# Stack reads of 72 rows per half of the heads, and another order of the transfers, in a transformer layer with an adapter

**Trace summary.** One profiled execution on the slowest core, in us unless ns is written; L12 is line 12 of the kernel. 1 busy time (PEld: TensorE's weight loads), 2 busy tenths in 40 slices (PEclk: granted clock), 3 DMA queues, 4 the chain that ended last, 5 costly groups with the idle time before them and its releaser, 6 DMA issues.

```text
span 255.2 us, 5815 instructions
## 1 busy us (share of the span) xinstructions
PE 227.1 (89%) x1820; PEld 169.1 (66%) x1820; DVE 207.1 (81%) x902; ACT 187.5 (73%) x410; POOL 86.2 (34%) x116
## 2 busy tenths in 40 slices
PE   0599997979599799999999999999999989998991
PEld 0377665655377577777777867786778667866871
DVE  2577995998559999689688997799778997864996
ACT  2459876976368578987698779877987768678570
POOL 3507032731209803440326033503350530010672
PEclk9999999999689999999999999999999999999998
DMA  4996799977990489669944896489848910000004
GB/s 132 301 384 173 196 241 355 380 266 166 315 366 17 136 211 385 216 168 234 385 154 119 202 384 237 132 161 349 301 134 208 380 43 3 0 4 1 0 27 140
DMA packets 32354, 51.06 MB, mean 200 GB/s; under 512 B 2810, under 2 KB 14491, under 8 KB 31316
## 3 DMA queue, kind: packets, MB, share of 16 engines
q1 hardware_dynamic: 32036, 50.63, 63.6%
q10 hardware_dynamic: 288, 0.07, 0.2%
HBM read 45.41 MB, written 5.28 MB: 199 GB/s over the span
## 4 chain that ended last, share of the span: by engine, by line
PE 57%; DVE 20%; DMA 9%; issue 6%; ACT 2%; SPq 2%; POOL 1%; DVEq 0%; ACTq 0%; POOLq 0%
PE bank L992 17%; PE bank L1080 10%; PE bank L1046 7%; PE bank L1039 6%; DVE F L813 6%; PE bank L1135 5%; DMA F<-in_fside 4%; PE bank L1150 3%; DVE F L825 3%; DMA kparts_dram<-parts 3%; PE bank L1160 1%; DVE u L886 1%; PE bank L1114 1%; DMA kparts_dram<-parts_next 1%; PE bank L1012 1%
## 5 line engine op out<-in xcount | busy, mean ns | idle before, releaser
L813 DVE CUSTOM_DVE_ANT_0 F<-bank,F 128x256 f32<-128x256 f32 x256 | 96.6, 418 | 29.0 <-PE bank L1046 23.8
L550 ACT ACTIVATE PT<-bank 128x512 f32<-128x512 f32 x128 | 73.0, 589 | 18.9 <-PE bank L992 18.1
L992 PE MATMUL bank<-idf,F 128*128 128x128 f32 x512 | 77.8, 274 | 0.7 <-ACT PT L550 0.7
L560 ACT ACTIVATE F<-F,mx 128x256 f32<-128x256 f32 x128 | 57.8, 504 | 12.4 <-DVE mx L813 12.1
L992 PEld LDWEIGHTS bank<-idf,F 128*128 128x128 f32 x512 | 60.3, 141 | 4.5 <-issue 2.2
L1039 PE MATMUL bank<-maskb,idb 128*128 128x512 bf16 x96 | 37.5, 391 | 10.7 <-DVE mx L813 6.1
L825 DVE TENSOR_SCALAR F<-F,mx 128x256 f32<-128x256 f32 x128 | 47.0, 408 | 0.0
L1046 PE MATMUL bank<-kstack,qstack 72*128 72x256 bf16 x240 | 46.6, 275 | 0.0
L373 POOL TENSOR_TENSOR F<-F,maskb 128x512 f32<-128x512 f32 x32 | 37.7, 1188 | 4.8 <-DMA F<-in_fside 4.7
L381 POOL TENSOR_SCALAR rstd<-mv 128x2 f32<-128x2 f32 (+2 forms) x18 | 4.1, 228 | 100.1 <-DVE mv L871 84.7
L1080 PE MATMUL bank<-PT,vaug 128*32 128x256 f32 x512 | 34.5, 388 | 0.5 <-ACT PT L550 0.5
(11 more groups left out here) (137 smaller groups left out, 303.1 us busy)
## 6 DMA issues: line engine op xcount, KB each, us to landing
F<-in_fside SPq DMA_DIRECT2D x32, 1024.0 KB, 12.5
kstack<-kparts_dram SPq DMA_DIRECT2D x21, 192.0 KB
qstack<-qparts_dram SPq DMA_DIRECT2D x21, 192.0 KB
kparts_dram<-parts SPq DMA_DIRECT2D x7, 192.0 KB, 2.1
qparts_dram<-parts SPq DMA_DIRECT2D x7, 192.0 KB, 2.3
x_sb<-in_x SPq DMA_DIRECT2D x8, 128.0 KB, 9.3
kparts_dram<-parts SPq DMA_DIRECT2D x7, 128.0 KB, 2.1
out<-x_sb SPq DMA_DIRECT2D x3, 256.0 KB, 2.2
```

The source lines that it names most:

```text
L550: nc.scalar.activation(PT[:, k % NPT, :, :], ZB[k % 2][:, :].rearrange("p (t q) -> p t q", t=QT), ACT.Exp, scale=(-1.0 if center_engine(h) ...
L560: last = nc.scalar.activation(z, z, ACT.Identity, bias=mx[:, n % 2, t, place(h):place(h) + 1], scale=-1.0)
L813: last = nc.vector.tensor_tensor_reduce(out=F[:, r, h % G, t, :], in0=SB[h % 2][:, t * S:(t + 1) * S], in1=F[:, r, h % G, t, :], scale=1.0 ...
L992: return mm(dst, src, idf[:, :], start=start, stop=stop, is_transpose=True)
```

**Starting point.**

| what | value |
|---|---|
| time, median of 3 runs | 256.63 us (254.79 to 257.43) |
| the profiled execution: own time, span | 256.96 us, 255.2 us |
| busy: PE, DVE, ACT, POOL | 227.1 us (89%), 207.1 (81%), 187.5 (73%), 86.2 (34%) |
| granted TensorE clock, slices 12 and 13 of 40 (70 to 83 us) | 6 and 8 tenths, otherwise 9 (90% or more) but the last, 8 |
| moved by the DMA engines | 51.06 MB, mean 200 GB/s |
| issue to landing: biases, parts stores, x | 12.5, 2.1 to 2.3, 9.3 us (medians) |

**Reference program.**

```python
emb = silu(sin_emb(timestep)) @ W_ada + b_ada            # scale, shift per sequence
x = ln(src) * (1 + scale) + shift
q, k, v = heads(x @ Wq + bq), heads(x @ Wk + bk), heads(x @ Wv + bv)
scores = q @ k.T / sqrt(8) + attention_bias              # bias: 8 x 16 x 256 x 256
probs = softmax(where(src_mask, -inf, scores))
x = x + (merge(probs @ v) @ Wo + bo)
x = x + gelu2((ln(x) * g2 + beta2) @ W1 + b1) @ W2 + b2  # gelu2(a) = a * sigmoid(1.702 a)
# adapter, one of 16 experts per sequence (domain_id), 32 features
hidden = gelu(x @ down_W.T + down_b)
hidden = where(valid, hidden @ expert_W[idx].T + expert_b[idx], hidden) + domain_emb[idx]
out = ln(hidden @ up_W.T + up_b + x) * ln_gamma + ln_beta
```

**Change tried.** Each stack is read as one transfer of 72 overlapping rows per half of the heads (before: three of 24 rows, all heads), with a semaphore for each half. The first biases of a sequence are issued behind its stacks, biases 2 and 3 of sequence 0 behind its parts. The feed-forward weights and x go one sequence a step; the experts are loaded at the start and used in step 0; their store and load move from ScalarE's queue to SyncE's. `hid` is filled once, with ones. The turning of the normalized context goes from head 10 to 11.

```diff
+            def windows(src, b, step):
+                v = src[b % 2].rearrange("j d h s -> (j d) (h s)")
+                row = H * S
+                return bass.AP(tensor=v.tensor, offset=v.offset,
+                               ap=[[step * row, NPARTS], [row, NPARTS * HD], [1, row]])
+            def load_stack(dst, src, b, half, done):
+                h0, h1 = half * H // 2, (half + 1) * H // 2
+                sp.dma_start(dst[0:KROWS, b % 2, h0:h1, :].rearrange("p h s -> p (h s)"),
+                             src[:, :, h0 * S:h1 * S]).then_inc(done[b % 2][half], 16)
...
-            load_bias(0, 2)
-            load_bias(0, 3)
+            sp.dma_start(expert_sb, expert).then_inc(sm["expert_in"], 16)
             for b in range(B):
                 if b >= 2:
                     load_mask(b)
-                    load_bias(b, 0)
...
+                if b == 0:
+                    load_bias(0, 2)
                 if b == 1:
                     load_mask(1)
                     load_x(2)
...
-                for i in range(NPARTS):
-                    sp.dma_start(kstack[i * NPARTS * HD:(i + 1) * NPARTS * HD, b % 2, h0:H, :]
...
+                load_stack(kstack, windows(kparts_dram, b, HD), b, first, k_in)
                 sp.wait_ge(parts_out[0], 16 * (b + 1))
-                for j in range(NPARTS):
-                    sp.dma_start(qstack[j * NPARTS * HD:(j + 1) * NPARTS * HD, b % 2, h0:H, :]
...
-                if b == 1:
-                    load_bias(1, 0)
-                    load_x(3)
-                    sp.dma_start(expert_sb, expert).then_inc(sm["expert_in"], 16)
-                    sp.dma_start(up_sb[:, :], up).then_inc(sm["up_in"], 16)
+                load_stack(qstack, windows(qparts_dram, b, 0), b, first, q_in)
+                if first == 0:
+                    load_stack(kstack, windows(kparts_dram, b, HD), b, 1, k_in)
+                    load_stack(qstack, windows(qparts_dram, b, 0), b, 1, q_in)
+                load_bias(b, 0 if b else NG - 1)
+                if 1 <= b < B - 2:
+                    load_x(b + 2)
+                if b == 2:
+                    sp.dma_start(wts_sb[:, 6 * D:], wts[:, 6 * D:]).then_inc(sm["w2_in"], 16)
                 for g in range(1, NG) if b >= 1 else ():
                     load_bias(b, g)
                 if b == 1:
-                    for i in range(4, B):
-                        load_x(i)
-                    sp.dma_start(wts_sb[:, 6 * D:], wts[:, 6 * D:]).then_inc(sm["w2_in"], 16)
+                    sp.wait_ge(sm["wsel_ready"], 3)
+                    sp.dma_start(wsel_dram, wsel_rows).then_inc(sm["wsel_out"], 16)
+                if b == 2:
                     sp.dma_start(down_sb[:, 0:A], down).then_inc(sm["down_in"], 16)
+                    sp.dma_start(up_sb[:, :], up).then_inc(sm["up_in"], 16)
+                    sp.wait_ge(sm["wsel_out"], 16)
+                    sp.wait_ge(sm["adapter_pads"], 4)
+                    sp.dma_start(wsel[0:A, :, :], wsel_dram.rearrange("b o a -> o b a")).then_inc(sm["wsel_in"], 16)
...
@@ GpSimd, hid_pads
-                pool.memset(hid[:, :, :], 0.0).then_inc(sm["adapter_pads"], 1)
-                pool.wait_ge(sm["adapter_pads"], 5)
-                pool.memset(hid[A:A + 1, :, :], 1.0).then_inc(sm["adapter_pads"], 1)
+                pool.memset(hid[:, :, :], 1.0).then_inc(sm["adapter_pads"], 1)
...
@@ TensorE, what comes behind (step, head)
-            drain = {(0, 0): [(turn_z1, 1)], (0, 1): [(project_qk, 1)], (1, 14): [(expert_weights, 0)], (2, 0): [(expert_bias, 0)],
+            drain = {(0, 0): [(turn_z1, 1)], (0, 1): [(project_qk, 1)], (0, 7): [(expert_weights, 0)],
+                     (0, 8): [(expert_weights, 1)], (0, 12): [(expert_bias, 0)],
```

More of the change, by code:

```diff
@@ L207, in cond_seq_kernel @@
         f_in = [sem(f"f_in{i}") for i in range(RING)]
-        q_in = [sem(f"q_in{i}") for i in range(2)]
-        k_in = [sem(f"k_in{i}") for i in range(2)]
+        q_in = [[sem(f"q_in{i}_{half}") for half in range(2)] for i in range(2)]
+        k_in = [[sem(f"k_in{i}_{half}") for half in range(2)] for i in range(2)]
         parts_out = [sem(f"parts_out{i}") for i in range(2)]
@@ L297, in _ @@
                     sp.wait_ge(sm["scores_done"], H * (b - 1))
-                h0 = WHOLE if b == 0 else 0
+                first = WHOLE * 2 // H if b == 0 else 0
                 sp.wait_ge(parts_out[1], 16 * 2 * (b + 1))
-                for i in range(NPARTS):
-                    sp.dma_start(kstack[i * NPARTS * HD:(i + 1) * NPARTS * HD, b % 2, h0:H, :]
-                                 .rearrange("p h s -> p (h s)"),
-                                 kparts_dram[b % 2, i:i + NPARTS].rearrange("j d h s -> (j d) (h s)")[:, h0 * S:H * S]
-                                 ).then_inc(k_in[b % 2], 16)
-                sp.wait_ge(parts_out[0], 16 * (b + 1))
-                for j in range(NPARTS):
-                    sp.dma_start(qstack[j * NPARTS * HD:(j + 1) * NPARTS * HD, b % 2, h0:H, :]
-                                 .rearrange("p h s -> p (h s)"),
-                                 qparts_dram[b % 2].rearrange("i d h s -> (i d) (h s)")[:, h0 * S:H * S]
-                                 ).then_inc(q_in[b % 2], 16)
-                if b == 1:
-                    load_bias(1, 0)
-                    load_x(3)
-                    sp.dma_start(expert_sb, expert).then_inc(sm["expert_in"], 16)
-                    sp.dma_start(up_sb[:, :], up).then_inc(sm["up_in"], 16)
+                load_stack(kstack, windows(kparts_dram, b, HD), b, first, k_in)
+                sp.wait_ge(parts_out[0], 16 * (b + 1))
+                load_stack(qstack, windows(qparts_dram, b, 0), b, first, q_in)
[7 more added lines that the diff above has]
+                    sp.dma_start(wts_sb[:, 6 * D:], wts[:, 6 * D:]).then_inc(sm["w2_in"], 16)
                 for g in range(1, NG) if b >= 1 else ():
@@ L422, in hid_pads @@
             def hid_pads(n):
-                pool.wait_ge(sm["wsel_mm"], 2)
-                pool.memset(hid[:, :, :], 0.0).then_inc(sm["adapter_pads"], 1)
-                pool.wait_ge(sm["adapter_pads"], 5)
-                pool.memset(hid[A:A + 1, :, :], 1.0).then_inc(sm["adapter_pads"], 1)
-                pool.wait_ge(sm["adapter_pads"], 6)
+                pool.wait_ge(sm["wsel_mm"], 3)
+                pool.memset(hid[:, :, :], 1.0).then_inc(sm["adapter_pads"], 1)
             def gamma_beta(j):
@@ L449, in _ @@
                      (0, 10): [(rstd1_out, 2 * QT, 3 * QT)], (1, 4): [(rstd1_out, 3 * QT, 4 * QT)],
-                     (2, 3): [(hid_pads, 1)], (2, 7): [(rstd1_out, 4 * QT, B * QT)]}
+                     (2, 3): [(hid_pads, 1)], }
+            for b in range(4, B):
+                drain[(b - 2, 9)] = [(rstd1_out, b * QT, (b + 1) * QT)]
             for n in range(-1, B):
@@ L616, in gelu @@
                 nc.scalar.activation(hid[0:A, b, :], hid[0:A, b, :], ACT.Gelu).then_inc(sm["ghid_ready"], 1)
[L618 to L627, removed]
             def adapter_out(k):
@@ L647, in _ @@
                      6: [(lambda c: th_out(c, 0), 2)], 7: [(lambda c: th_out(c, 1), 2)],
-                     5: [(residual_out, -1)], 9: [(mask_bias, -1)], 10: [(x3_out, 2), (ctxT_out, 1)],
+                     5: [(residual_out, -1)], 9: [(mask_bias, -1)], 10: [(x3_out, 2)], 11: [(ctxT_out, 1)],
                      12: [(x2_out, 1)], 13: [(hid_out, 2)]}
             y2, z = B - 2, B - 1
-            drain = {(2, 3): [(wsel_store, 0)], (3, 3): [(wsel_load, 0)], (3, 15): [(adapter_out, 0), (adapter_out, 1)],
+            drain = {(3, 15): [(adapter_out, 0), (adapter_out, 1)],
                      (B, 3): [(hT_out, y2)],
@@ L729, in norm1 @@
                     dve.wait_ge(sm["t1_done"], b - 1)
-                dve.wait_ge(sm["rstd1_ready"], min(b, 4) + 1)
+                dve.wait_ge(sm["rstd1_ready"], b + 1)
                 for t in range(QT):
@@ L753, in _ @@
                                     ).then_inc(sm["ada_ready"], 1)
[L756 to L766, removed]
             def domains(n):
@@ L787, in domains, with wsel_out @@
                 assert dchain[0] == 6
[L789 to L795, removed]
+            stats1(QT, 2 * QT)
+            domains(0)
+            norm1(1)
+            for k, w in enumerate((1, 0)):
+                dve.wait_ge(sm["qk_ready"], 2 * (k + 1))
+                nc.vector.tensor_tensor(out=qk_rest[:, w, :], in0=qk_exact(0)[:, w, :], in1=parts[:, w, 0, :],
+                                        op=ALU.subtract).then_inc(sm["rest_ready"], 1)
+                dve.wait_ge(sm["rest_ready"], k + 1)
+                nc.vector.tensor_copy(parts[:, w, 1, :], qk_rest[:, w, :]).then_inc(sm["part2_ready"], 1)
+                dve.wait_ge(sm["part2_ready"], k + 1)
+                nc.vector.tensor_tensor(out=parts[:, w, 2, :], in0=qk_rest[:, w, :], in1=parts[:, w, 1, :],
+                                        op=ALU.subtract).then_inc(sm["parts_ready"], 1)
+            def wsel_out(i):
```

(38 more changed lines are left out.)

**Effect.** New time over old: 1.345, so slower.

The changed kernel took 343.06 us (341.88 to 345.85, 4 runs) against 256.73 us before: a ratio of 1.345, 95% interval 1.336 to 1.354. A third slower, where 248.5 us had been predicted. Ratios here are taken over fast runs alone, so they differ a little from the quotient of two medians.

What follows compares the result with a forecast made beforehand. TensorE was taken to set the pace away from start and end, 25.38 us a step, and transfers to set it ahead of that; 2.8 + 5.5 + 1.5 - 1.5 = 8.3 us less, from 256.6 to 248.5 us, range 244 to 254.5.

Steps and rivals of the forecast that it cites:

- a late load of biases: Start of the kernel: VectorE stands 2.79 us until 41.91 for sequence 1's first biases; all of it expected gone.
- a late stack: First head of sequence 2: TensorE stands 2.84 us for stacks; step 6.7 us above 25.38, 5.5 expected gone.
- the experts' work: Step 0: the experts' multiplications and copies move there, where TensorE and VectorE have little room; 1.5 us back.
- The way to a slower kernel that the prediction named: First biases behind stacks come late for sequences 2 to 7: 2.79 us each, 16.7 us, about 265 us; slower: chance 0.08.
- 2 to 3: Step to 108.23, with the clearing of hid on GpSimd: 2.4 us above 25.38, 1.5 expected gone.
- The later steps: Steps from sequence 4 on: no change expected, because the stacks there are not waited for.

**Why the prediction was wrong.**

The prediction added up waits at the start (a late load of biases, a late stack, the experts' work) and came to 8.3 us less, 248.5 us. It measured 343.06. The step that failed is a term that the sum lacked: the time of the new stack reads. One transfer of 72 rows was taken, without a reason, to move as fast as three of 24, and the prediction argued only about how early the transfers are issued. That term measured 89 us: with only these reads put back to transfers of 24 rows the changed kernel went from 343.06 to 253.72 us. Put alone into the kernel before, the new reads cost 56.3 us (312.22 against 255.88).

**Main cause.** The new source pattern is led by a dimension of 3 (its first, outermost one), and such a transfer kept about 3 of the 16 DMA engines busy: their mean busy share was 0.15 to 0.20 while only stacks moved, against 0.60 to 0.74 before, 10 to 12 engines, where the pattern is led by 24. Two transfers, q's and k's for one half of the heads, 590 KB, took 12.3 us from the first issue at 111.95 to the landing at 124.21, that is 48 GB/s. With the stacks read as three transfers of 24 rows in the very same order the kernel took 253.72 us; with those three transfers led by 3 again it took 345.65; with one transfer of 72 rows led by 72 (of other rows than the reference needs, as many bytes) it took 250.64. So neither the size nor the new order makes the slowdown, the leading dimension does. The Trainium skill, "DMA: Bandwidth & Descriptors", section "Why a DMA increments its semaphore by 16 and not by 1", says that a transfer runs on the largest number of engines up to 16 that divides the slowest dimension of both its patterns; for 3 against 72 that is 3, for 24 against 24 it is 12. The trace agrees: the shares above are 0.15 to 0.20, where 3/16 is 0.19, and 0.60 to 0.74, where 12/16 is 0.75.

**How a few slow engines hold up the rest.** The biases' own transfers are wide, yet 1 MB of them issued at 75.50, behind the stacks, landed at 97.12, 21.6 us later. In the next step they were issued at 115.15. The DMA engines were all busy from 119 to 120 us (a share of 1.11 by the profile's count). The share was back at 0.19 from 123 to 124, about 3 engines, and only at about 136.3 had the biases landed. So most engines had nothing left to move while those biases were still 12 us from landing, and the landing hung on the few that carried the stacks. That the biases' part stood there behind the stacks' rows is an inference from these times, as the profile gives only the mean of all engines. The Trainium skill, "DMA: Bandwidth & Descriptors", section "Queues, rings and completion order", says that each engine takes a queue's descriptors in ring order. These times fit that. In the kernel after this becomes a loop of about 39 us: 12.2 us from the biases' landing (97.12) through the first heads to the next parts (109.33), 2.6 to store them until the stacks are issued (111.95), 24.4 for stacks and first biases (136.3). VectorE stands 83.1 us in all for first biases, 2.8 us before; the span grew by 86.7.

**The way to a slower kernel that the prediction named** was that first biases, now behind the stacks, come late in every sequence. That is what happened, but it was priced at the 2.79 us of sequence 1, 265 us in all, and dismissed on the ground that parts come some 15 us before the next first head. VectorE stood 11.9 us for them on average (83.1 in seven waits), up to 14.6, instead of 2.79, since the stacks ahead of them had become slow. With fast stacks the same order made the kernel 1.1% faster (three transfers of 24 rows) and 2.2% faster (one led by 72), so the order alone was rightly dismissed.

**The sum of the gains**, read from the run in which the stacks were read by one transfer led by 72 (its profiled execution 250.6 us, span 248.8 against 255.2; the intervals are those between value projections on TensorE's timeline):

| interval | expected change | before | led by 72 | change |
|---|---|---|---|---|
| sequence 0 to 1 | -2.8 + 1.5 | 24.18 | 24.25 | +0.07 |
| 1 to 2 | -5.5 | 32.04 | 24.65 | -7.39 |
| 2 to 3 | -1.5 | 27.57 | 26.30 | -1.27 |
| 3 to 7 | 0 | 103.41 | 105.34 | +1.93 |

- The wait for sequence 1's first biases was to vanish; it fell from 2.79 to 1.23 us, and with the experts' work in that step nothing was gained there.
- The stall at sequence 2 was under-priced at 5.5 us: the stacks were there in time, TensorE's granted clock no longer fell in that step (1.00 from 66 to 80 us, where the kernel before has 0.74 from 64 to 67.5 and 0.82 from 70 to 77), and 7.39 us went, all of the excess. The drop before lies in slices 11 and 12, 63.8 to 76.6 us, and not at 70 to 83 us as the table of the kernel before has it.
- The later steps were to stay as they were. Those from 3 to 6 became 0.86 to 0.87 us longer, the last one 0.67 us shorter. The statistics of a later x on VectorE can't be all of it: they now lie in the first two of the three (at 125.60 and 151.85) and not in the third. GpSimd's work on the variance behind them, 0.9 us, lies in all three (from 102.21, 130.28 and 156.53), just ahead of the mask's addition for a head, and not in the last step; that it is the cause is argued from the place, no run took it alone.

Together -6.66 us between the projections, against -8.3 expected. That these come near each other is in part luck: the stall gave 1.9 us more than expected, and the later steps lost 1.9 us. The picture of the start was right in its main term; it was worth a few microseconds beside the 89 that the unpriced pattern cost.

**What to carry to other kernels.**

Before merging several transfers into one, look at the leading dimension of both patterns as they are written: a leading dimension of 3 can turn a 12-engine transfer into a 3-engine one while bytes, rows and partitions stay the same (here a DMA share of 0.60 to 0.74 became 0.15 to 0.20). A narrow transfer can hold up wide ones queued behind it (here 1 MB landed 21.6 us after its issue), so price it by the landing of the next wide one; a DMA share near a small fraction of sixteenths while a queue is backlogged is its mark. When a rival's cause is right but its price comes from a wait in the old kernel, ask whether the change alters the speed of what is ahead in the queue.

**What the runs showed of the hardware that was not expected.**

- A transfer led by 3 ran at a DMA share of 0.13 to 0.23 whether it had 24 or 72 rows; one led by 24 or 72 at 0.58 to 0.76 where such transfers followed each other without a gap; stretches that took in the start of the stacks or a gap between their issues had less, down to 0.28.
- With three transfers of 24 rows led by 3, 70 to 74 GB/s moved at a share of 0.18 to 0.19 in stretches of 5 to 6 us. With rows of 4 KB that makes 23 to 26 GB/s for each busy engine, an estimate from these two columns. The 48 GB/s from issue to landing is less: that time also holds the start of the transfers and a stretch in which the biases moved on most of the engines.
- TensorE's granted clock was low in its long stands and behind one: it was 0.55, near the lower of its two levels (1.2 of 2.4 GHz), in the stretch 92 to 97 us, in which TensorE did nothing, and 0.65 in the 7.5 us from 97.50, of which it was busy for 6.93. In a later stand, 170 to 174 us, it was 0.63. Its busy time rose from 227.1 to 245.4 us with the same 1820 products.

Windows of the kernel after, as above:

```profile
92.00:97.00 5.00, 0.00 (x0) 0.00 (x0) 0.00 (x0) 0.00 (x0) 0.00 (x0) 0.55 0.94 306
97.50:105.00 7.50, 6.93 (x32) 5.51 (x33) 5.48 (x28) 4.72 (x12) 2.07 (x3) 0.65 0.42 147
```
